# An embedding-sum recommendation tower on one core: two tables moved from one-hot lookup to gathers, the last chunk split in two

## The chip, the cores and the metric

The kernel runs on one NeuronCore of a Trainium2 chip. The metric is device time in microseconds of one execution, lower is better. The engines are PE (matrix), DVE (vector), ACT (scalar), POOL (here only the issuer of gathers) and SP (the issuer of all other DMAs).

## The reference, cut to what matters

39 embedding tables of 64 columns are looked up for a batch of 2048, and the 39 rows of each sample are summed. The outer product of that sum with itself goes through a 4096 x 256 matrix, then with 16 dense features through a three-layer MLP.

```
e = stack([tbl_f[ids[:, f]] for f in range(39)], axis=1)     # 2048 x 39 x 64
s = sum(e, axis=1)                                           # 2048 x 64
z = (s[:, :, None] * s[:, None, :]).reshape(2048, 4096) @ p_weight   # 4096 x 256
h = concatenate([z, dense_ctx], axis=1)                      # 2048 x 272
h = maximum(h @ W_top1 + b_top1, 0)                          # 512
h = maximum(h @ W_top2 + b_top2, 0)                          # 256
y = h @ W_top3                                               # 2048 x 1
```

17 tables have 1000 rows, 12 have 1250, 7 have 12500 and 3 have 125000.

## The kernel before

**Two ways to look up.** "Hot" tables (N_HOT = 24: all 17 of 1000 rows, 7 of the 1250-row ones) are looked up by matmul: a table is cut in blocks of 125 rows (8 or 10 blocks), a one-hot of the ids is built for each block, and PE adds table block x one-hot into acc_ps, a tile of 4 banks of 512 columns of the batch. "Cold" tables (COLD = 15) are gathered: POOL issues one indirect DMA per table and tile of 128 samples, 16 tiles in all, into six slots of `gathered`; DVE sums a tile over its tables (sum_tile, L517 on) into cold_sum, which frees the slot.

**Passes and visits.** The batch is done in two passes of 1024 samples (PASS_CHUNKS = 2 chunks of CB = 512 columns). Each pass visits every hot table, so there are 48 visits. A visit has 4 or 5 groups of two blocks; a group is 4 matmuls of 125 x 512 (2 blocks x 2 chunks), so 16 or 20 per visit. The rows of a table are split into a rounded and a residual half (high on ACT L379, low on DVE L483). One-hots are built by DVE straight from the ids (build, L493) or by ACT from a coded form of them (extract, L387) that DVE makes one visit ahead (encode, L503). on_act says which group is whose: ACT has 2 or 3 of a visit, by parity. Four slots of one-hots lie between builders and PE.

**After the lookups** of a pass, fold(c) (PE, L670 on) adds the lower half of acc_ps onto the upper and the four tiles of cold_sum, so that bank c of acc_ps holds the sums s of chunk c twice. ACT copies it to s_sb (copy_sum, L414), SP stores it to DRAM twice (store_sum, L262) and loads it back in rotations (load_windows, L274): nine loads of two windows (the last of one) for each chunk, in 4 slots, two DMAs each. DVE multiplies s by each window (product, L567, three buffers), 17 steps per chunk, and PE multiplies each product with a tile of pair weights (outer_step, L735, fp32, two matmuls of 512 columns that the trace shows as four passes). The pair weights are 17 tiles that SP loads as two halves (pair_tiles, L257 and L258) and DVE adds (pair_weights, L534). Then come hidden1 (L691, L701), hidden2 (L709) and output (L717), with ACT's relus (L400) and copies between.

**Order around the change.** It is written out by hand. Chunks 0 and 1 are done inside the visits of the second pass: from visit OUTER_FIRST[c] on, 9 visits take STRIDE = 2 steps each (OUTER_FIRST = 27 and 39). Chunks 2 and 3 come after the last visit. SP's queue runs through `for v in range(3, VISITS)`: load_ids(v), which waits until DVE has built visit v - 3, load_table(v + 1), then, at N_HOT - 4 <= v < N_HOT + 4, two pair tiles each, the last pair tile at v = N_HOT + 4, and then windows_of_visit: at v = OUTER_FIRST[c] + 1 the store of the sum and the first eight window DMAs. DVE waits for all pair tiles at the end of visit OUTER_FIRST[0] - 1:

```
                if v == OUTER_FIRST[0] - 1:
                    dve.wait_ge(pair_w_landed, 16 * 2 * (PAIR_TILES // 2 + 1))
                    for k in range(3):
                        pair_weights(k)
```

Instructions of an engine run in the order written; a wait holds up all that is behind it on that engine, a DMA issue on SP's queue included. In the tail the order on PE is fold(2), MLP(1), outer(2), hidden1(2), fold(3), hidden2(2), output(2), outer(3), MLP(3).

## Time and profile before

| | us |
|---|---|
| median of 3 runs | 450.19 |
| lowest, highest | 448.76, 456.54 |
| the profiled execution | 447.36 |
| its span, first to last instruction | 445.6 |

The profile is of one execution. Its page gives busy time by engine, the chain of work that ended last, groups of instructions by line, and DMA issues; the trace behind it gives timelines, waits and busy time by stretch. The chain that ended last has PE with 63% of the span, DVE 17%, ACT 9%, DMA 5%. PE's lookups (L661) are 25% of it and the outer steps (L735) 22%. A row of a timeline is: start, length, engine, line, operation, output <- inputs, shapes, count, and in brackets the idle time before it with what ended it.

### The profile page before, as it was taken

What the parts mean: (1) busy time and instruction counts of PE and PEld (TensorE: products, weight loads), DVE (VectorE), ACT (ScalarE), POOL (GpSimd) and SP (SyncE); (2) the same over time, 40 slices, a digit from 0 to 9 for tenths busy, and PEclk for the clock granted to TensorE, in tenths of its full rate; (3) what the DMA queues carried; (4) which work ended last, traced back from release to release, by engine and by line L of the source; (5) the groups of instructions that cost most, each with busy time, mean ns of one, the idle gap of its engine ahead of it and who ended that gap; (6) DMA issues with size and microseconds to landing.
All of it is one profiled execution on the core that took longest, in us unless ns stands there. A gap on an engine that the chain in (4) does not pass through costs nothing.

```text
span 445.6 us, 4285 instructions
## 1 busy us (share of the span) xinstructions
PE 395.4 (89%) x1288; PEld 237.5 (53%) x1288; DVE 295.3 (66%) x478; ACT 258.1 (58%) x203; POOL 258.0 (58%) x244
## 2 busy tenths in 40 slices
PE   0787997876887868999998999999999999999997
PEld 0565765655665654656664547566664344434442
DVE  3999899888888658999860657968741366025400
ACT  2399798996889956678666578556633100210022
POOL 6777777787787777778777777777770000000000
PEclk9999899999999969999999999999999999999999
DMA  7545477546776898994441697672118440089000
GB/s 169 154 151 132 117 154 167 141 125 177 197 205 202 208 228 206 251 209 99 114 116 35 138 228 172 147 175 52 24 38 196 100 118 0 0 192 219 15 0 0
DMA packets 37789, 59.83 MB, mean 134 GB/s; under 512 B 11180, under 2 KB 14210, under 8 KB 37702
## 3 DMA queue, kind: packets, MB, share of 16 engines
q1 hardware_dynamic: 30086, 51.68, 45.6%
q0 software_dynamic: 7680, 7.88, 9.2%
q8 instruction: 10, 0.16, 0.2%
q14 instruction: 13, 0.11, 0.1%
HBM read 58.25 MB, written 1.16 MB: 133 GB/s over the span
## 4 chain that ended last, share of the span: by engine, by line
PE 63%; DVE 17%; ACT 9%; DMA 5%; issue 4%; SPq 2%; DVEq 0%; ACTq 0%
PE acc_ps L661 25%; PE z_ps L735 22%; DVE onehot L493 9%; ACT onehot L387 7%; PE h_ps L709 5%; PE z_ps L701 3%; PE h_ps L701 3%; DVE codes L503 2%; DVE cold_sum L520 2%; DMA ids_bc<-ids_rows 2%; DVE halves L483 1%; DMA s_rows<-s_sb 1%; ACT halves L379 1%; PE acc_ps L717 1%; SPq L274 1%
## 5 line engine op out<-in xcount | busy, mean ns | idle before, releaser
L361 POOL DMA_INDIRECT gathered<-in_tbl,index x240 | 257.8, 1074 | 75.1 <-issue 72.8
L661 PE MATMUL acc_ps<-onehot,halves 125*128 125x512 f32 x824 | 212.9, 411 | 47.0 <-DVE onehot L493 29.3
L387 ACT ACTIVATE onehot<-codes 125x2048 fp32r<-125x2048 int16 (+1 forms) x110 | 206.7, 1907 | 57.2 <-PE acc_ps L661 49.9
L661 PEld LDWEIGHTS acc_ps<-onehot,halves 125*128 125x128 f32 x824 | 155.7, 193 | 103.3 <-issue 49.9
L493 DVE TENSOR_SCALAR onehot<-ids_bc,code_sb 125x1024 fp32r<-125x1024 int16 x184 | 127.4, 746 | 18.9 <-PE acc_ps L661 18.4
L735 PE MATMUL z_ps<-prod,wa 128*128 128x512 f32 x256 | 113.0, 593 | 0.7 <-DVE prod L567 0.7
L567 DVE TENSOR_TENSOR prod<-acc_ps,win 128x512 f32<-128x512 f32 x68 | 45.5, 685 | 58.5 <-DMA win<-s_rows 31.2
L735 PEld LDWEIGHTS z_ps<-prod,wa 128*128 128x128 f32 x256 | 48.4, 189 | 56.4 <-issue 54.7
L503 DVE TENSOR_SCALAR codes<-ids_bc,mask_sb 125x1024 int16<-125x1024 int16 x94 | 42.9, 497 | 39.2 <-ACT onehot L387 26.8
L379 ACT ACTIVATE halves<-stage 125x512 fp32r<-125x512 f32 (+1 forms) x48 | 31.0, 645 | 14.8 <-DMA stage<-in_tbl 14.7
L419 ACT ACTIVATE late<-z_ps 128x512 f32<-128x512 f32 x8 | 4.3, 596 | 55.8 <-PE z_ps L738 55.8
L483 DVE TENSOR_TENSOR halves<-stage,halves 125x512 fp32r<-125x512 f32 (+1 forms) x48 | 34.4, 719 | 2.9 <-ACT halves L379 2.6
L400 ACT ACTIVATE late<-h_ps,b_sb 128x512 f32<-128x512 f32 x16 | 11.0, 687 | 33.8 <-PE h_ps L709 21.2
L520 DVE TENSOR_REDUCE cold_sum<-gathered 128x64 f32<-128x960 f32 x16 | 29.4, 1839 | 0.1
L709 PE MATMUL h_ps<-late,w_sb 128*128 128x512 f32 x64 | 28.1, 592 | 0.0
L709 PEld LDWEIGHTS h_ps<-late,w_sb 128*128 128x128 f32 x64 | 12.1, 190 | 14.4 <-issue 14.4
L701 PE MATMUL z_ps<-late,w_sb 128*128 128x512 f32 x32 | 15.9, 618 | 0.0
L701 PE MATMUL h_ps<-late,w_sb 128*128 128x512 f32 x32 | 14.8, 605 | 0.1
L400 ACT ACTIVATE late<-z_ps,b_sb 128x512 f32<-128x512 f32 x8 | 5.5, 688 | 13.2 <-PE z_ps L701 13.2
L701 PEld LDWEIGHTS h_ps<-late,w_sb 128*128 128x128 f32 x32 | 5.7, 189 | 7.4 <-issue 6.0
L701 PEld LDWEIGHTS z_ps<-late,w_sb 128*128 128x128 f32 x32 | 5.4, 189 | 5.8 <-issue 5.8
L717 PE MATMUL acc_ps<-late,w_sb 128*1 128x512 f32 x16 | 7.5, 591 | 0.0
(37 smaller groups left out, 67.7 us busy)
## 6 DMA issues: line engine op xcount, KB each, us to landing
win<-s_rows SPq DMA_DIRECT2D x64, 256.0 KB, 5.7
ids_bc<-ids_rows SPq DMA_DIRECT2D x47, 256.0 KB, 4.0
stage<-in_tbl SPq DMA_DIRECT2D x48, 240.0 KB
gathered<-in_tbl,index POOLq DMA_INDIRECT x240, 3.3
wa<-in_pair_a SPq DMA_DIRECT2D x8, 256.0 KB, 4.3
late<-in_pair_b SPq DMA_DIRECT2D x8, 256.0 KB, 4.9
s_rows<-s_sb SPq DMA_DIRECT2D x4, 256.0 KB, 3.1
w_sb<-in_W_top SPq DMA_DIRECT2D x2, 512.0 KB, 7.5
```

The costliest lines, as they stand in the source:

```text
L361: nc.gpsimd.indirect_dma_start(out=gathered[:, t % GATHER_SLOTS, g, :], out_offset=None, in_=tables[f], in_offset=bass.IndirectOffsetOnAxi ...
L379: nc.scalar.activation(hi, rows, ACT.Copy).then_inc(high_ready, 1)
L387: nc.scalar.activation(onehot[0:ROWS_P, n % SLOTS, :], code.bitcast(u16) if g in (0, 3) else code, ACT.Relu, bias=EXTREME[g], scale=-1.0 i ...
L483: nc.vector.tensor_tensor(lo, rows, hi.bitcast(fp32), ALU.subtract).then_inc(low_ready, 1)
L493: last = nc.vector.tensor_scalar(onehot[0:ROWS_P, n % SLOTS, i * WIDTH:(i + 1) * WIDTH], ids_bc[0:ROWS_P, v % IDS, :] if v else ids_first[ ...
L503: last = nc.vector.tensor_scalar(codes[0:ROWS_P, v % CODES, i * WIDTH:(i + 1) * WIDTH], ids_bc[0:ROWS_P, v % IDS, :], mask_sb[0:ROWS_P, i: ...
L520: nc.vector.tensor_reduce(cold_sum[:, t, 0, :], gathered[:, slot, :, :].rearrange("p g e -> p e g"), AX.X, ALU.add).then_inc(slot_free, 1)
L567: nc.vector.tensor_tensor(prod[:, n % PRODS, :], acc_ps[:, c, :], win[:, w % WIN_SLOTS, k % WINDOWS, :], ALU.mult)\
L661: last = nc.tensor.matmul(acc_ps[:, s * PASS_CHUNKS + a, :], halves[0:ROWS_P, v % HALVES, block_row(g, i), :], onehot[0:ROWS_P, n % SLOTS, ...
L701: last = nc.tensor.matmul((h_ps, z_ps)[m // 2][:, m % 2, :], w1_sb[:, k, m * P:(m + 1) * P], z_sb[:, k, :], start=False, stop=k == 1)
L709: last = nc.tensor.matmul(h_ps[:, m, :], w2_sb[:, k, m * P:(m + 1) * P], h1_sb[:, k, :], start=k == 0, stop=k == 3)
L735: last = nc.tensor.matmul(z_ps[:, m, :], wa[:, k, columns], prod[:, n % PRODS, :], start=k == 0, stop=False)
```

## The change

Four parts:

1. Two tables of 1250 rows go from hot to cold: N_MID 7 to 5, so 22 hot and 17 cold tables. 44 visits instead of 48, 17 gathers per tile instead of 15.
2. The first outer product starts at the third visit of the second pass (OUTER_FIRST N_HOT + 2 for N_HOT + 3) and the second at N_HOT + 13 (for N_HOT + 15). Pair tiles are still loaded at N_HOT - 4 to N_HOT + 4. The visits at which DVE sums gathered tiles are a list now, and stand before the products of the visit.
3. The last chunk of 512 columns becomes two parts of 256 (PARTS = 5, PART_WIDTH). Both come from bank 3 of the accumulator; the fifth part's sums go to bank 0. Its own fold, store, windows, 17 steps and MLP.
4. fold(3) stands before hidden1(2); fold(4) stands between hidden1(3) and hidden2(3).

```diff
-N_SMALL, N_MID = 17, 7
+N_SMALL, N_MID = 17, 5
...
-OUTER_FIRST = (N_HOT + 3, N_HOT + 15)
+PARTS = 5
+ACC_BANK = (0, 1, 2, 3, 3)
+ACC_COLUMN = (0, 0, 0, 0, CB // 2)
+SUM_BANK = (0, 1, 2, 3, 0)
+PART_WIDTH = (CB, CB, CB, CB // 2, CB // 2)
+PART_TILES = [sum(PART_WIDTH[:c]) // P for c in range(PARTS + 1)]
+
+OUTER_FIRST = (N_HOT + 2, N_HOT + 13)
 STRIDE = 2
+SUM_VISITS = (7, 12, 17, 21, N_HOT + 2, N_HOT + 5, N_HOT + 8, N_HOT + 10, N_HOT + 14, N_HOT + 17, N_HOT + 20)
...
-                    sp.dma_start(win[half * EMB:(half + 1) * EMB, w % WIN_SLOTS, 0:count, :],
-                                 bass.AP(s_rows, (c * COPIES * EMB + first) * CB, [[CB, EMB], [CB, count], [1, CB]]))\
+                    sp.dma_start(win[half * EMB:(half + 1) * EMB, w % WIN_SLOTS, 0:count, 0:PART_WIDTH[c]],
+                                 bass.AP(s_rows, (c * COPIES * EMB + first) * CB,
+                                         [[CB, EMB], [CB, count], [1, PART_WIDTH[c]]]))\
                         .then_inc(win_landed[w % WIN_SLOTS], 16)
...
-                if v < N_HOT and v % 6 == 5:
-                    sum_tile(v // 6)
+                if v in SUM_VISITS:
+                    sum_tile(SUM_VISITS.index(v))
...
-                if v >= N_HOT and (v - N_HOT) % 3 == 2:
-                    sum_tile(4 + (v - N_HOT) // 3)
-            for c in range(PASS_CHUNKS, CHUNKS):
+            sum_tile(11)
+            for c in range(PASS_CHUNKS, PARTS):
                 for k in range(STEPS):
-                    product(c, k)
-                    if c == 2 and k % 5 == 4:
-                        sum_tile(12 + k // 5)
+                    multiply(c, k)
                     if k == 4:
                         dense_parts(c)
-                if c == 2:
-                    sum_tile(TILES - 1)
+                    if c == 2 and k in (10, PAIR_TILES):
+                        sum_tile(12 if k == 10 else 13)
+                    if c == 3 and k in (8, PAIR_TILES):
+                        sum_tile(14 if k == 8 else 15)
...
             def fold(c):
-                pe.wait_ge(acc_copied, c + 1)
+                bank, at, width = SUM_BANK[c], ACC_COLUMN[c], PART_WIDTH[c]
+                pe.wait_ge(acc_copied, ACC_BANK[c] + 1)
+                if c == PARTS - 1:
+                    pe.wait_ge(y_copied, 1)
...
-            for k in range(STEPS):
-                outer_step(2, k)
-            hidden1(2)
-            fold(3)
-            hidden2(2)
-            output(2)
-            for k in range(STEPS):
-                outer_step(3, k)
-            hidden1(3)
-            hidden2(3)
-            output(3)
+            for c in range(PASS_CHUNKS, PARTS):
+                for k in range(STEPS):
+                    outer_step(c, k)
+                if c == 2:
+                    fold(3)
+                hidden1(c)
+                if c == 3:
+                    fold(4)
+                hidden2(c)
+                output(c)
```

The functions of PE, ACT, DVE and SP that work on a chunk take its width and bank from the new tuples in the same way, and the order on ACT follows that on PE (copy_sum(3) before hidden1(2), copy_sum(4) between hidden1(3) and hidden2(3)).

SP's queue at the start of the second pass, around the last pair tile. Before (late and wa are the halves of the pair tiles, 128x256 the last one; ids_bc the ids of a visit, stage a table):

```order
L251 DMA ids_bc<-ids_rows 128x1024
L241 DMA stage<-in_tbl 120x512
L241 DMA stage<-in_tbl 5x512
L257 DMA wa<-in_pair_a 128x256
L258 DMA late<-in_pair_b 128x256
L326 DMA w1d_four<-w1d_parts 16x512 x4
L262 DMA s_rows<-s_sb 64x2x512
L274 DMA win<-s_rows 64x1024 x8
L251 DMA ids_bc<-ids_rows 128x1024
```

And now:

```order
L270 DMA s_rows<-s_sb 64x2x512
L283 DMA win<-s_rows 64x1024 x8
L259 DMA ids_bc<-ids_rows 128x1024
L249 DMA stage<-in_tbl 120x512
L249 DMA stage<-in_tbl 5x512
L265 DMA wa<-in_pair_a 128x256
L266 DMA late<-in_pair_b 128x256
L337 DMA w1d_four<-w1d_parts 16x512 x4
L283 DMA win<-s_rows 64x1024 x2
```

The last pair tile stood before the store and the windows and now stands behind them.

DVE at the same place, from the visit that ends with the first weight sums (wa) to the first products. Before, those are visits 26 and 27:

```order
L503 TENSOR_SCALAR codes<-ids_bc,mask_sb 125x1024 x2
L493 TENSOR_SCALAR onehot<-ids_bc,code_sb 125x1024 x4
L483 TENSOR_TENSOR halves<-stage,halves 125x8x64
L534 TENSOR_TENSOR wa<-wa,late 64x256
L534 TENSOR_TENSOR wa<-wa,late 128x256 x2
L520 TENSOR_REDUCE cold_sum<-gathered 128x64
L523 COPY cold_sum<-cold_sum 128x64
L503 TENSOR_SCALAR codes<-ids_bc,mask_sb 125x1024 x2
L493 TENSOR_SCALAR onehot<-ids_bc,code_sb 125x1024 x2
L483 TENSOR_TENSOR halves<-stage,halves 125x8x64
L567 TENSOR_TENSOR prod<-acc_ps,win 128x512
```

Now, visits 23 and 24:

```order
L520 TENSOR_SCALAR codes<-ids_bc,mask_sb 125x1024 x2
L510 TENSOR_SCALAR onehot<-ids_bc,code_sb 125x1024 x2
L500 TENSOR_TENSOR halves<-stage,halves 125x8x64
L551 TENSOR_TENSOR wa<-wa,late 64x256
L551 TENSOR_TENSOR wa<-wa,late 128x256 x2
L520 TENSOR_SCALAR codes<-ids_bc,mask_sb 125x1024 x2
L510 TENSOR_SCALAR onehot<-ids_bc,code_sb 125x1024 x4
L500 TENSOR_TENSOR halves<-stage,halves 125x8x64
L537 TENSOR_REDUCE cold_sum<-gathered 128x64
L540 COPY cold_sum<-cold_sum 128x64
L586 TENSOR_TENSOR prod<-acc_ps,win 128x512
```

The first weight sums, and the wait in front of them, stand behind the second visit of the pass instead of the third.

PE in the tail, from the end of an outer product to the next. Before, from chunk 2 to chunk 3:

```order
L738 MATMUL z_ps<-prod_last,w_last 128x512 x2
L691 MATMUL h_ps<-dense_sb,w1d_sb 128x512 x2
L701 MATMUL h_ps<-late,w_sb 128x512 x4
L691 MATMUL z_ps<-dense_sb,w1d_sb 128x512
L701 MATMUL z_ps<-late,w_sb 128x512 x2
L691 MATMUL z_ps<-dense_sb,w1d_sb 128x512
L701 MATMUL z_ps<-late,w_sb 128x512 x2
L673 MATMUL acc_ps<-acc_sb,fold_sb 128x512
L678 MATMUL acc_ps<-eye_sb,cold_sum 128x128 x4
L709 MATMUL h_ps<-late,w_sb 128x512 x8
L717 MATMUL acc_ps<-late,w_sb 1x512 x2
L735 MATMUL z_ps<-prod,wa 128x512 x32
```

Now, from the fourth part to the fifth:

```order
L762 MATMUL z_ps<-prod_last,w_last 128x256 x2
L713 MATMUL h_ps<-dense_sb,w1d_sb 128x256 x2
L723 MATMUL h_ps<-late,w_sb 128x256 x4
L713 MATMUL z_ps<-dense_sb,w1d_sb 128x256
L723 MATMUL z_ps<-late,w_sb 128x256 x2
L713 MATMUL z_ps<-dense_sb,w1d_sb 128x256
L723 MATMUL z_ps<-late,w_sb 128x256 x2
L693 MATMUL acc_ps<-acc_sb,fold_sb 128x256
L699 MATMUL acc_ps<-eye_sb,cold_sum 128x128 x2
L732 MATMUL h_ps<-late,w_sb 128x256 x8
L740 MATMUL acc_ps<-late,w_sb 1x256 x2
L759 MATMUL z_ps<-prod,wa 128x256 x32
```

Between the fold, from which the next windows come, and the next outer product stand the same ten matmuls, at half the width.

## Rows read from the trace of the kernel before

**Rows 1.** The page: the span, and busy time of each engine

```profile
span 445.6 us, 4285 instructions
...
PE 395.4 (89%) x1288; PEld 237.5 (53%) x1288; DVE 295.3 (66%) x478; ACT 258.1 (58%) x203; POOL 258.0 (58%) x244
```

**Rows 2.** By stage: busy us of PE, PEld, DVE, ACT, POOL; PEclk, DMA share, GB/s

```profile
20.00:60.00 40.00, 34.24 (x136) 26.11 (x137) 36.98 (x61) 34.69 (x25) 31.16 (x30) 0.96 0.46 129
...
340.00:380.00 40.00, 39.97 (x95) 16.88 (x94) 21.18 (x29) 3.78 (x7) 0.00 (x0) 1.00 0.39 90
```

**Rows 3.** Timeline of PE around the start of the second pass: start, us

```profile
145.79 1.05 PE L678 MATMUL acc_ps<-eye_sb,cold_sum 128*128 128x128 f32 x8
...
151.97 3.91 PE L661 MATMUL acc_ps<-onehot,halves 125*128 125x512 f32 x16 [1.30 <-DVE onehot L493]
...
159.42 6.37 PE L661 MATMUL acc_ps<-onehot,halves 125*128 125x512 f32 x16 [3.55 <-DVE onehot L493]
```

**Rows 4.** The chain that ended last, 174 to 182 us: start, us, what

```profile
174.74 3.44 PE z_ps L735 x8
178.17 3.65 PE acc_ps L661 x16
```

**Rows 5.** Timeline of PE in the first pass, visits of 10-block tables

```profile
116.37 4.78 PE L661 MATMUL acc_ps<-onehot,halves 125*128 125x512 f32 x20 [0.29 <-DVE onehot L493]
...
128.04 4.80 PE L661 MATMUL acc_ps<-onehot,halves 125*128 125x512 f32 x20 [0.29 <-DVE onehot L493]
```

**Rows 6.** Timeline of ACT at the start of the second pass

```profile
145.19 0.62 ACT L379 ACTIVATE halves<-stage 125x512 fp32r<-125x512 f32 x1
```

**Rows 7.** Timeline of SP's DMA issues at the start of the second pass

```profile
146.81 0.43 SPq L258 DMA_DIRECT2D late<-in_pair_b  x1
...
152.24 0.68 SPq L262 DMA_DIRECT2D s_rows<-s_sb  x1
155.41 4.98 SPq L274 DMA_DIRECT2D win<-s_rows  x8
160.49 0.53 SPq L251 DMA_DIRECT2D ids_bc<-ids_rows  x1
```

**Rows 8.** Timeline of DVE at the start of the second pass

```profile
153.77 1.28 DVE L534 TENSOR_TENSOR wa<-wa,late 64x256 f32<-64x256 f32 x3
...
168.49 0.88 DVE L503 TENSOR_SCALAR codes<-ids_bc,mask_sb 125x1024 int16<-125x1024 int16 x2 [6.29 <-DMA ids_bc<-ids_rows]
169.29 2.74 DVE L493 TENSOR_SCALAR onehot<-ids_bc,code_sb 125x1024 fp32r<-125x1024 int16 x4
```

**Rows 9.** DMA issues: transfer, queue, count, KB each, median us to landing

```profile
gathered<-in_tbl,index POOLq DMA_INDIRECT x240, 3.3
wa<-in_pair_a SPq DMA_DIRECT2D x8, 256.0 KB, 4.3
...
w_sb<-in_W_top SPq DMA_DIRECT2D x2, 512.0 KB, 7.5
```

**Rows 10.** The same columns for one stretch behind the wait at 159

```profile
160.00:162.00 2.00, 2.00 (x6) 1.61 (x5) 1.76 (x4) 0.18 (x1) 1.70 (x2) 0.50 1.01 247
```

**Rows 11.** All transfers into tile win, from issue to landing

```profile
DMA to landing us min/median/max: 2.5/5.4/9.6
```

**Rows 12.** Timeline of PE in the tail

```profile
386.15 1.02 PE L673 MATMUL acc_ps<-acc_sb,fold_sb 128*128 128x512 f32 x2
...
387.90 7.03 PE L709 MATMUL h_ps<-late,w_sb 128*128 128x512 f32 x16
...
397.41 27.70 PE L735 MATMUL z_ps<-prod,wa 128*128 128x512 f32 x64 [0.67 <-DVE prod L567]
...
425.51 0.73 PE L691 MATMUL h_ps<-dense_sb,w1d_sb 64*128 64x512 f32 x2
```

**Rows 13.** The page's groups: the gathers on POOL, busy, mean, idle before

```profile
L361 POOL DMA_INDIRECT gathered<-in_tbl,index x240 | 257.8, 1074 | 75.1 <-issue 72.8
```

123 lines of the change are left out of this document (68 added, 55 removed).

## The prediction

> **What bounds the kernel now.** I read the page's busy shares first, then busy time by stage, then each engine's timeline where the stages change, then the DMA issues. PE is busy 89% of the span and no other engine above 66% [rows 1], but that average hides two regimes. In the first pass over the tables PE is busy 34.24 of 40 us, DVE 36.98 and ACT 34.69; in the tail PE is busy 39.97 of 40 [rows 2]. So the first pass is bound by the builders of one-hots, DVE and ACT together: there a table costs what they need for it. From the second pass on PE sets the time, except in one hole at the start of that pass: between 151.97 and 174.74 PE does three lookups of 16 matmuls and two outer steps, with waits between, where the steady state is 3.65 and 3.44 us for a visit's lookup and steps [rows 3, 4].
>
> I number visits from the pass's start: r0 is the first of pass 2 (visit 24 before, 22 after), r4 the fifth.
>
> **Term 1, first pass, -11.7 us.** Two visits of 10-block tables go, one even and one odd. A pair of such visits lasts from 116.37 to 128.04, 11.67 us [rows 5]. Four tiles of gathered rows are still summed in this pass (visits 7, 12, 17, 21 for 5, 11, 17, 23), so nothing comes back. That tile 3 has landed by visit 21 follows from the gather rate under term 5.
>
> **Term 2, second pass, -9.1 us.** The same two tables are 2 x 20 lookup matmuls. Here PE is the bound, and 16 of them take 3.65 us on the chain [rows 4], 0.228 each, so 40 take 9.1. The outer products that ran in these visits do not go, they run in the others.
>
> **Term 3, start of pass 2, +11.5 us.** This is where the change costs. DVE waits, at the end of the visit before the first outer product, until all 17 tiles of pair weights have landed. That visit moves from r2 to r1 with OUTER_FIRST. SyncE loads the last tile at r4 in both kernels. The store of the sum and the first eight window loads are issued one iteration after OUTER_FIRST: at r4, behind that tile, before; at r3, ahead of it, now. So the last tile is now queued behind the windows, and behind DVE waits everything for r2: its one-hots, the first products, and with them PE.
>
> By the rows, on the clock of the kernel before:
> - fold(0) ends at 145.79 + 1.05 = 146.8 [rows 3]. ACT is free at 145.19 + 0.62 = 145.8 [rows 6], waits for it and copies in 0.6: 147.5.
> - The store takes from 152.24 to 155.41, 3.2 [rows 7]: 150.7. Eight window issues last 4.98: 155.8. Then come load_ids (0.53), two table loads and the pair tile's own two issues, at 0.43 each [rows 7]: 158.0.
> - Landing: the load behind the same eight windows before, ids at 160.49, let DVE go on at 168.49, 8.0 us later [rows 7, 8]; the median of the larger pair tiles, issued with no windows ahead, is 4.3 [rows 9]. The queue behind the windows is the same, so I take 7.5: 165.5.
> - DVE then does three weight sums (1.28), the encode (0.88) and the first two halves of a one-hot (half of 2.74) [rows 8]: PE starts r2 at 169.1. It ran out of r1's one-hots at about 152, so it idles 17 us.
> - After an idle of 3.55 us before 159.42 the rows at 160 show a granted clock of 0.50 (the 1.2 GHz level), and 16 lookups took 6.37 us instead of 3.91 [rows 3, 10]. I charge the same once: r2's lookup ends at 175.4, its two outer steps (3.5) at 178.9, r3's lookup and steps at 186.0, r4's lookup at 189.6.
> - Before, the same set (lookups r0 to r4, steps 0 to 3) ended at 174.74 + 3.44 = 178.2 [rows 4]. Loss 11.4 to 11.5.
> Below: the tile lands after 4.3 and no half clock, +6. Above: 9.6, as the longest window load took [rows 11], and the half clock for one visit more, +16.
>
> The rest of this edit is free. The wait for products(0) that it was to bring forward is not reached, since DVE stands at the weights. The sum of tile 4 (2.1) now stands before r2's products, but PE is then still on the slow lookup. For the second outer product everything moves from r15 to r13; its sum is copied at r12, ahead of ACT's relus that wait for PE anyway.
>
> **Term 4, the tail, +4.5 us.** In pieces:
> - The fold of the third chunk goes before the MLP and has two tiles for four. Before: 386.15 to 387.90 and 0.67 idle before 397.41, 2.4 in all [rows 12]; after 0.9: -1.5. The store and windows are then covered by the whole MLP of 17.8 us (425.51 to 443.3) and not by its last 8.8.
> - The last outer product becomes two of half width. 27.7 us are 64 passes of 0.43 [rows 12]; eight passes of 128 columns in a fold took 1.05, 0.13 each with the last one's drain [rows 3], so a pass goes by its columns down to that size, 256 take 0.215, and nothing is gained or lost: 14 + 14. The MLP twice at half width: +0.5 for ACT latencies.
> - One fold more: +0.9.
> - The hand-over of the fifth part. fold(4) stands behind hidden1(3), and only hidden2(3) and output(3) cover it: half of the 8.8 from 387.90 to 396.7 [rows 12], 4.4. At full width the chain from fold to first outer step lasted from 387.9 to 397.41, 9.5. Half width shortens copy, product and bytes, not the round trips: I take 8.0, so +3.6 stand open. Below 0 (all covered), above 5.1 (as at full width).
> - An idle of 3.6 is as long as the one that halved the clock [rows 3, 10], between 0 and 2.5: +1.2. The last copy is shorter: -0.2.
>
> The Trainium skill (page "DMA: Bandwidth & Descriptors", section "Anatomy of one DMA — SWDGE (gpsimd) path") puts about 2.0 us fixed on each DMA plus bytes over 436 GB/s. The store of 256 KB takes 3.2 in the trace [rows 7] against its 2.6. By that rule, as an estimate, half width saves 0.3 on the store and as much on the first windows, the hand-over would be 8.4 and the sum 0.4 more: it speaks against splitting, which pays the fixed part twice.
>
> **Term 5, the gathers, 0.** 32 more, at (257.8 + 72.8)/240 = 1.38 us each [rows 13]: 272 end at about 378, tile 15 is in by 381 (3.3 to landing [rows 9]) and summed by 383. fold(4) stands at about 405 by the sum below. What hides them is PE; without term 3 the margin would be 10 us. The slots come free as before, since tile t-6 is summed long before tile t starts. One MB more of rows over the whole span is nothing to the queues.
>
> **Sum.** 445.6 - 11.7 - 9.1 + 11.5 + 4.5 = 440.8 us of span [rows 1]. The profiled execution is 447.36, 1.8 more than its span: 442.6. The median of the runs shown is 450.19, 2.8 above that execution; carried over, 445.4. I forecast 445, 1.2% less than before, which a measurement of this kernel (about 2%) cannot tell from no change.
>
> **Rivals.**
> A, clearly faster: the pair weights do not stall. If the last tile overtakes the windows in the queue, or DVE's later start is made up elsewhere, term 3 is at most what the hole before already cost, 0: span 429.3, 433.9 on the median's scale. For it: the hole before was 9 us long too, and its end was set by a load behind the same windows. Against: now two visits stand behind the wait instead of one, and the issue at 158 is in the order of the code. Halfway between, +6, gives 439.9.
>
> B, slower: the windows of the two half parts. Before, a window load takes two rows of 512 as one run of 4 KB; now the rows keep their pitch of 512 with 256 used, so each run is 1 KB. A half part moves 2.2 MB in 14.1 us, 156 GB/s. Eight window loads and the ids behind them, 2.4 MB, were issued and in within 13.1 us (155.41 to 168.49), 180 GB/s [rows 7, 8]. Should the rate fall with the run's length to a quarter, 45, each half would take 49 us: span 510. It turns to clearly slower from 106 GB/s, 21 us for each, span 454.6, 459 on the median's scale. Against: w2 has runs of 1 KB, and the two weight loads, 512 KB each, land in 7.5 us in a full queue [rows 9], 70 GB/s for one among several.
> The Trainium skill (same page, "Specifications") sets the floor for line rate at 512 B; by it B costs nothing. No row here shows such window loads alone.
>
> C, the gathers bind the end: at 1.48 us each instead of 1.38, all along, tile 15 is summed at 411, 5 us late: 450 on the median's scale. Against: 22 us of slack at the measured mean, and nothing else new stands in POOL's queue.
>
> **Chances.** Forecast with its own spread (439 to 452) 0.60, A 0.20, in between faster than 441.2 0.05, C 0.05, B 0.10. Of the forecast's share 0.07 lies under 441.2 too. Faster by over 2% 0.32, within 2% 0.58, slower 0.10. The range takes in A's near side and the upper bounds of terms 3 and 4: 432 to 454.
>
> **What would show it.** DVE idle of about 18 us before its first wa sum, released by the load of late or wa, and PE idle of about 17 behind it, granted clock 0.50 after; SyncE issuing the pair tile after eight windows. Two fewer visit pairs: pass 2 begins 11.7 earlier. PE idle of about 3.6 before the fifth part's first step, released by DVE's product and that by its window. The last gather near 378 and nobody waiting for it. Wrong if DVE's first weight sum follows r1 within 10 us (A), or if PE waits for DVE's products all through the two half parts (B).

## The result, and the profile after

| | before | after |
|---|---|---|
| median of the runs (20 each) | 451.78 us | 448.37 us |
| lowest, highest | 448.76, 456.54 | 446.60, 451.13 |
| the profiled execution | 447.36 | 447.50 |
| its span | 445.6 | 445.7 |
| mean granted clock in it | 0.989 | 0.966 |

The ratio of the times is 0.993, with a 95% interval from 0.9905 to 0.9954: 0.7% faster, where 1.2% was forecast. The sign is right, and within 2% as forecast. The two profiled executions don't show even that: their spans are alike. The reason is in the runs of before. They reach from 448.8 to 456.5 us, and the one that was profiled, 447.36, lies below all of them: its trace is that of an unusually fast execution (more on this under the reasons).

First the page of after: the span, busy time by engine, and three groups of instructions (busy us, mean ns of one, then idle time of the engine before them with what ended it).

```profile
span 445.7 us, 4339 instructions
PE 381.2 (86%) x1316; PEld 244.5 (55%) x1316; DVE 281.9 (63%) x467; ACT 239.2 (54%) x199; POOL 285.0 (64%) x276
L372 POOL DMA_INDIRECT gathered<-in_tbl,index x272 | 284.8, 1047 | 84.9 <-issue 82.6
L537 DVE TENSOR_REDUCE cold_sum<-gathered 128x64 f32<-128x1088 f32 x16 | 33.0, 2060 | 0.1
L551 DVE TENSOR_TENSOR wa<-wa,late 128x256 f32<-128x256 f32 (+1 forms) x16 | 6.7, 421 | 20.6 <-DMA late<-in_pair_b 20.5
```

The last line shows in one row what the change costs at the start of the second pass: DVE adds the halves of the pair weights in 6.7 us, and sat idle 20.6 us for them, 20.5 of it until a load of `late` came in. The line above it says that no sum of gathered rows was ever waited for (0.1 us over 16).

The timeline of PE in after, where pass 2 starts and in the tail (start, length, count, and in brackets the idle time before it with what ended it; L678 is the lookup, L759 the outer step, L693 the fold):

```profile
77.79 9.17 PE L678 MATMUL acc_ps<-onehot,halves 125*128 125x512 f32 x32 [2.42 <-DVE onehot L510]
...
131.10 5.50 PE L678 MATMUL acc_ps<-onehot,halves 125*128 125x512 f32 x16 [2.14 <-DVE onehot L510]
...
161.17 6.32 PE L678 MATMUL acc_ps<-onehot,halves 125*128 125x512 f32 x16 [17.34 <-DVE onehot L510]
167.32 3.60 PE L759 MATMUL z_ps<-prod,wa 128*128 128x512 f32 x8
...
290.45 3.70 PE L759 MATMUL z_ps<-prod,wa 128*128 128x512 f32 x8 [1.51 <-DVE prod L586]
...
315.57 3.70 PE L759 MATMUL z_ps<-prod,wa 128*128 128x512 f32 x8 [0.81 <-DVE prod L586]
324.51 1.13 PE L693 MATMUL acc_ps<-acc_sb,fold_sb 128*128 128x512 f32 x2
...
400.27 6.31 PE L759 MATMUL z_ps<-prod,wa 128*128 128x256 f32 x28 [0.50 <-DVE prod L586]
...
419.68 14.05 PE L759 MATMUL z_ps<-prod,wa 128*128 128x256 f32 x64 [2.17 <-DVE prod L586]
```

These rows stand beside [rows 3, 4, 12]. r0 starts at 131.10 for 141.18. In front of r2 PE stood for 17.34 us, where before had 3.55 at the longest in this part. As in the prediction, r0 to r4 are the first five visits of the second pass. From the fifth part's row one reads that 64 passes of 256 columns took 14.05 us, 0.22 each, with 2.17 us of waiting in front.

DVE in after, at the same places (compare [rows 8]):

```profile
157.69 1.21 DVE L551 TENSOR_TENSOR wa<-wa,late 64x256 f32<-64x256 f32 x3 [20.52 <-DMA late<-in_pair_b]
...
406.20 2.02 DVE L537 TENSOR_REDUCE cold_sum<-gathered 128x64 f32<-128x1088 f32 x1
419.11 0.76 DVE L586 TENSOR_TENSOR prod<-acc_ps,win 128x256 f32<-128x256 f32 x2 [10.65 <-DMA win<-s_rows]
```

And SP's queue (compare [rows 7]):

```profile
139.01 0.69 SPq L270 DMA_DIRECT2D s_rows<-s_sb  x1
142.19 4.96 SPq L283 DMA_DIRECT2D win<-s_rows  x8
147.26 0.53 SPq L259 DMA_DIRECT2D ids_bc<-ids_rows  x1
149.05 0.43 SPq L266 DMA_DIRECT2D late<-in_pair_b  x1
...
413.33 0.62 SPq L270 DMA_DIRECT2D s_rows<-s_sb  x1
415.76 12.23 SPq L283 DMA_DIRECT2D win<-s_rows  x18
```

Read upwards from DVE's row: DVE went on at 157.69, the half tile it waited for had been issued at 149.05, behind the store, 3.2 us for that to land, eight windows of 4.96 us, and the ids. From issue to DVE's start it took 8.6 us.

The granted clock behind the pause (window, PE, PEld, DVE, ACT and POOL busy, each but the first with its count; then the granted clock, the DMA share and MB moved):

```profile
160.00:162.00 2.00, 0.83 (x2) 0.76 (x3) 2.00 (x4) 0.00 (x0) 1.70 (x2) 0.50 0.15 26
164.00:166.00 2.00, 2.00 (x6) 1.52 (x5) 1.97 (x5) 0.98 (x1) 1.61 (x2) 0.50 0.20 32
```

After 17.34 us of idle PE ran at 0.50, the 1.2 GHz level ("the half clock" below), and 16 lookup matmuls took 6.32 us, where 3.9 is the full pace; the next outer step was at its full pace (3.60 us for eight).

By stage, from the starts of the rows named:

| stage | before | after | difference | forecast |
|---|---|---|---|---|
| start to r0 | 141.2 | 131.1 | -10.1 | -11.7 |
| r0 to the end of r4's lookup and steps 0 to 3 | 37.0 | 50.4 | +13.4 | +11.5 |
| the rest of pass 2, to fold(2) | 150.9 | 143.0 | -7.9 | -9.1 |
| fold(2) to the end | 116.5 | 121.2 | +4.7 | +4.5 |
| sum | 445.6 | 445.7 | +0.1 | -4.8 |

### The profile page after: what moved, and what is told of

Same layout as the page of the kernel before. It is cut to its first block, busy times and chain, and to the rows that moved or that the text cites. A ratio compares the mean times of both kernels' runs of the same rounds, so it can differ in the third digit from the quotient of the medians.

```text
span 445.7 us, 4339 instructions
## 1 busy us (share of the span) xinstructions
PE 381.2 (86%) x1316; PEld 244.5 (55%) x1316; DVE 281.9 (63%) x467; ACT 239.2 (54%) x199; POOL 285.0 (64%) x276
## 4 chain that ended last, share of the span: by engine, by line
PE 64%; DVE 17%; ACT 7%; DMA 5%; issue 4%; SPq 2%; DVEq 0%; ACTq 0%
PE z_ps L759 24%; PE acc_ps L678 23%; DVE onehot L510 9%; ACT onehot L398 6%; PE h_ps L732 5%; PE z_ps L723 4%; PE h_ps L723 3%; DVE cold_sum L537 3%; DVE codes L520 2%; DMA late<-in_pair_b 2%; PE acc_ps L740 1%; DVE halves L500 1%; DMA s_rows<-s_sb 1%; SPq L283 1%; ACT halves L390 1%
## 5 line engine op out<-in xcount | busy, mean ns | idle before, releaser
L372 POOL DMA_INDIRECT gathered<-in_tbl,index x272 | 284.8, 1047 | 84.9 <-issue 82.6
L678 PE MATMUL acc_ps<-onehot,halves 125*128 125x512 f32 x744 | 197.3, 419 | 56.9 <-DVE onehot L510 39.4
L398 ACT ACTIVATE onehot<-codes 125x2048 fp32r<-125x2048 int16 (+1 forms) x100 | 188.1, 1907 | 79.1 <-PE acc_ps L678 68.5
L678 PEld LDWEIGHTS acc_ps<-onehot,halves 125*128 125x128 f32 x744 | 143.4, 197 | 107.4 <-issue 56.6
L510 DVE TENSOR_SCALAR onehot<-ids_bc,code_sb 125x1024 fp32r<-125x1024 int16 x164 | 113.5, 746 | 18.3 <-PE acc_ps L678 18.0
L759 PE MATMUL z_ps<-prod,wa 128*128 128x512 f32 (+1 forms) x320 | 114.0, 509 | 5.0 <-DVE prod L586 5.0
L586 DVE TENSOR_TENSOR prod<-acc_ps,win 128x512 f32<-128x512 f32 (+1 forms) x85 | 48.0, 580 | 67.9 <-PE z_ps L759 35.4
L759 PEld LDWEIGHTS z_ps<-prod,wa 128*128 128x128 f32 x320 | 60.2, 190 | 51.3 <-issue 42.8
L537 DVE TENSOR_REDUCE cold_sum<-gathered 128x64 f32<-128x1088 f32 x16 | 33.0, 2060 | 0.1
L732 PE MATMUL h_ps<-late,w_sb 128*128 128x512 f32 (+1 forms) x80 | 28.3, 507 | 0.0
L551 DVE TENSOR_TENSOR wa<-wa,late 128x256 f32<-128x256 f32 (+1 forms) x16 | 6.7, 421 | 20.6 <-DMA late<-in_pair_b 20.5
L723 PE MATMUL z_ps<-late,w_sb 128*128 128x512 f32 (+1 forms) x40 | 16.4, 533 | 0.0
L723 PE MATMUL h_ps<-late,w_sb 128*128 128x512 f32 (+1 forms) x40 | 15.1, 520 | 0.1
L411 ACT ACTIVATE late<-z_ps,b_sb 128x512 f32<-128x512 f32 (+1 forms) x10 | 6.0, 602 | 13.5 <-PE z_ps L723 13.5
```

The costliest lines, as they stand in the source:

```text
L372: nc.gpsimd.indirect_dma_start(out=gathered[:, t % GATHER_SLOTS, g, :], out_offset=None, in_=tables[f], in_offset=bass.IndirectOffsetOnAxi ...
L398: nc.scalar.activation(onehot[0:ROWS_P, n % SLOTS, :], code.bitcast(u16) if g in (0, 3) else code, ACT.Relu, bias=EXTREME[g], scale=-1.0 i ...
L510: last = nc.vector.tensor_scalar(onehot[0:ROWS_P, n % SLOTS, i * WIDTH:(i + 1) * WIDTH], ids_bc[0:ROWS_P, v % IDS, :] if v else ids_first[ ...
L537: nc.vector.tensor_reduce(cold_sum[:, t, 0, :], gathered[:, slot, :, :].rearrange("p g e -> p e g"), AX.X, ALU.add).then_inc(slot_free, 1)
L586: nc.vector.tensor_tensor(product, acc_ps[:, SUM_BANK[c], 0:width], win[:, w % WIN_SLOTS, k % WINDOWS, 0:width], ALU.mult).then_inc(prod_r ...
L678: last = nc.tensor.matmul(acc_ps[:, s * PASS_CHUNKS + a, :], halves[0:ROWS_P, v % HALVES, block_row(g, i), :], onehot[0:ROWS_P, n % SLOTS, ...
```

## The experiments

Two theories were to be told apart. Mine: DVE's wait for the last pair tile costs some 10 to 12 us, because the tile stands behind the windows in SP's queue. The rival: whatever stands behind the windows is late, and the hole only changes its name when the pair tile is moved. The other runs weigh the parts of the change one by one, and then what is left. Each ratio is to the kernel before, run beside it on the same chip (its medians there 452.3, 451.3, 451.6 and 452.3), with its 95% interval.

**1. The pair tiles one visit earlier** (after, changed in SP's queue alone):

```diff
-                if N_HOT - 4 <= v < N_HOT + 4:
-                    pair_tiles((v - N_HOT + 4) * 2, 2)
-                if v == N_HOT + 4:
+                if N_HOT - 5 <= v < N_HOT + 3:
+                    pair_tiles((v - N_HOT + 5) * 2, 2)
+                if v == N_HOT + 3:
                     pair_tiles(PAIR_TILES, 1)
```

> The changed kernel with every pair tile loaded one visit earlier, so that the last one is issued ahead of the store of the sum and the first eight windows. My theory (the 17.3 us pause of PE at the start of pass 2 is DVE's wait for that one tile, queued behind 2 MB of windows): the wait goes from 20.5 us to under 2, the visit r2 starts near 141 instead of 161, and the next thing that is late is the ids load still behind the windows, as in the kernel before; from the start of r0 to the end of r4's lookup 37 us instead of 50.5, so about 13 us less than the changed kernel: 435, ratio to the kernel before 0.963. Rival (anything behind the windows holds the pass up, the tile is only the first of them): the wait moves to the ids of r4 or to the first window and 5 us or less are won: 443 or more, ratio 0.98 or more.

Measured: 438.32 us, ratio 0.971 [0.963, 0.980], 10.1 us less than after, where 13 were expected and at most 5 by the rival. From r0 to the end of r4's lookup it is 37.9 us (37 expected), 12.5 less than in after; some 3 us were lost ahead of r0, which starts at 134.2 here and at 131.1 in after. The timelines of DVE and PE in it:

```profile
140.77 1.22 DVE L552 TENSOR_TENSOR wa<-wa,late 64x256 f32<-64x256 f32 x3 [1.23 <-DMA late<-in_pair_b]
...
157.30 0.88 DVE L521 TENSOR_SCALAR codes<-ids_bc,mask_sb 125x1024 int16<-125x1024 int16 x2 [4.84 <-DMA ids_bc<-ids_rows]
```

```profile
159.65 5.50 PE L679 MATMUL acc_ps<-onehot,halves 125*128 125x512 f32 x16 [4.08 <-DVE onehot L511]
```

The wait of 20.52 us is 1.23 now: the pause is the pair tile's. The rival is half right: the ids of r4, queued behind the same windows, now hold DVE 4.84 us and PE 4.08, much as the ids of r5 did in before (6.29, [rows 8]), and the lookup behind that hole is at the half clock again (5.50 for 16).

**2. The first outer product one visit earlier, alone, in the kernel before:**

```diff
-OUTER_FIRST = (N_HOT + 3, N_HOT + 15)
+OUTER_FIRST = (N_HOT + 2, N_HOT + 15)
```

> The kernel before with one number changed: the first outer product from the second pass's third visit (N_HOT + 2), nothing else. My theory: this alone makes the pause; from the start of r0 to the end of r4's lookup 50 us instead of 37, so 12 to 13 us slower than before: 464, ratio 1.027. Rival (the pause needs the 17 gathers per tile or the sums that stand before the products in the changed kernel): within 3 us of before, ratio 0.994 to 1.007.

Measured: 469.52 us, ratio 1.042 [1.035, 1.049]. DVE and PE in it:

```profile
166.41 1.22 DVE L534 TENSOR_TENSOR wa<-wa,late 64x256 f32<-64x256 f32 x3 [20.34 <-DMA late<-in_pair_b]
...
284.51 0.88 DVE L503 TENSOR_SCALAR codes<-ids_bc,mask_sb 125x1024 int16<-125x1024 int16 x2 [7.11 <-DMA ids_bc<-ids_rows]
```

```profile
169.89 5.91 PE L661 MATMUL acc_ps<-onehot,halves 125*128 125x512 f32 x16 [18.03 <-DVE onehot L493]
...
286.87 5.47 PE L661 MATMUL acc_ps<-onehot,halves 125*128 125x512 f32 x16 [5.89 <-DVE onehot L493]
```

The same pause, 18.03 us on PE, in a kernel in which nothing else is changed. From r0 to the end of r4 it is 49.1 us in it, 12.1 more than in the profile of before (and 8.0 more than in a second profile of before, see experiment 9). The run is some 17 us slower, more than that and more than the 12 to 13 expected; part of the rest is the second hole at 284.51, which the kernel before has not: with the first product a visit earlier and the second where it was, its store and windows are issued late, and the ids of a visit stand behind them. After moves both products and has no such hole. So this run confirms the mechanism, puts its size at 8 to 12 us, and over-states its price in after.

**3. The split of the last chunk and the fold order, alone** (after with 24 one-hot tables, both products and all sums of tiles where before has them):

```diff
-N_SMALL, N_MID = 17, 5
+N_SMALL, N_MID = 17, 7
...
-OUTER_FIRST = (N_HOT + 2, N_HOT + 13)
+OUTER_FIRST = (N_HOT + 3, N_HOT + 15)
-SUM_VISITS = (7, 12, 17, 21, N_HOT + 2, N_HOT + 5, N_HOT + 8, N_HOT + 10, N_HOT + 14, N_HOT + 17, N_HOT + 20)
+SUM_VISITS = (5, 11, 17, 23, N_HOT + 2, N_HOT + 5, N_HOT + 8, N_HOT + 11, N_HOT + 14, N_HOT + 17, N_HOT + 20)
```

and in pass 2 sum_tile stands behind the visit's products again.

> The last chunk in two parts and the folds in front, with 24 hot tables, the outer products at N_HOT + 3 and N_HOT + 15 and the sums after the products, all as before. My theory: term 4 alone; the tail from the end of the second outer product is 121 us instead of 116.5, of which PE waits 2 to 3.5 for the fifth part's first product: 4.5 us slower than before, 456, ratio 1.010. Rival (the split pays for itself, because shorter instructions drain sooner): ratio 1.000 or less. Rival B of the prediction (1 KB runs make the half parts DMA bound): ratio 1.02 or more.

Measured: 457.66 us, ratio 1.015 [1.009, 1.022]. The medians differ by 5.4 us, and the interval stands for 4 to 10. From fold(2) to the end it is 120.5 us in its profile, 4.0 more than in that of before. The row in front of the fifth part:

```profile
426.59 14.05 PE L761 MATMUL z_ps<-prod,wa 128*128 128x256 f32 x64 [2.28 <-DVE prod L586]
```

The rival, that the split pays for itself, is refuted. The split and the fold order by themselves cost about what term 4 said, with 2.28 us in front of the fifth part instead of 3.6.

**4. Both loads out of the way:** experiment 1, and the ids of r4 and the table of r5 issued before the windows.

```diff
-                load_ids(v)
-                if v + 1 < VISITS:
-                    load_table(v + 1)
+                if v != OUTER_FIRST[0] + 2:
+                    load_ids(v)
+                    if v + 1 < VISITS:
+                        load_table(v + 1)
+                if v == OUTER_FIRST[0] + 1:
+                    load_ids(v + 1)
+                    load_table(v + 2)
```

> As e1_pair_ahead, and also the ids and the table of r4 and r5 (one iteration of SyncE's queue) ahead of the store and the windows. If each pause is set by the first small load behind the windows, this takes away the second one too: the visit r3 does not wait, the next wait is for the ids of r5, whose issue stands behind the window gated by the second product; r0 to the end of r4's lookup 32 to 34 us, 3 to 5 us less than e1_pair_ahead: 431, ratio 0.955. If the queue of 2 MB is what counts and not the order, it equals e1_pair_ahead within 1 us.

Measured: 433.18 us, ratio 0.964 [0.955, 0.972]. PE in it, at r2, behind r4, at fold(2) and at its end:

```profile
145.20 5.29 PE L683 MATMUL acc_ps<-onehot,halves 125*128 125x512 f32 x16 [1.72 <-DVE onehot L515]
...
164.50 3.60 PE L764 MATMUL z_ps<-prod,wa 128*128 128x512 f32 x8
...
307.56 1.13 PE L698 MATMUL acc_ps<-acc_sb,fold_sb 128*128 128x512 f32 x2
...
402.93 15.74 PE L764 MATMUL z_ps<-prod,wa 128*128 128x256 f32 x64 [2.34 <-DVE prod L591]
```

r0 starts at 132.33, and the lookup of r4 ends at 164.50: with r0 to r4 at 32.2 us the hole is all but gone (50.4 in after, 37.0 in before). It is 5.1 us less than in experiment 1 by the medians: the order of the loads decides, and not that 2 MB stand in the queue. The last row has the half clock that term 4 allowed for: 15.74 us for work that took 14.05 in after, behind an idle of 2.34 us (2.17 in after).

**5. What is left of the edit priced as free:** experiment 4 with pass 2's sums of tiles behind the products, as in the kernel before.

```diff
-                if v in SUM_VISITS:
+                if v in SUM_VISITS and v < N_HOT:
                     sum_tile(SUM_VISITS.index(v))
...
+                if v in SUM_VISITS and v >= N_HOT:
+                    sum_tile(SUM_VISITS.index(v))
```

> e4_pair_ids_ahead with DVE's sums of gathered tiles behind the products of their visit in the second pass, as in the kernel before. In e4_pair_ids_ahead PE waits 1.51 and 0.81 us for products behind a sum in two 10-block visits. My theory (this part, which I had priced at nothing, costs 1 to 2 us): both waits go, of which 0.7 come back as a wait for one-hots, as in the kernel before: 1 to 2 us less than e4_pair_ids_ahead, 431.5 to 432. Rival (the waits only move, DVE is the bound in these visits): the same within 0.5 us.

Measured: 431.05 us, ratio 0.957 [0.952, 0.963], 2.1 less than experiment 4 (run on another chip), with intervals that overlap. The timelines say more. The two waits in front of outer steps are gone, and one of 0.86 us in front of a lookup has come:

```profile
162.85 3.60 PE L766 MATMUL z_ps<-prod,wa 128*128 128x512 f32 x8
...
274.60 4.79 PE L685 MATMUL acc_ps<-onehot,halves 125*128 125x512 f32 x20 [0.86 <-DVE onehot L515]
...
304.12 1.12 PE L700 MATMUL acc_ps<-acc_sb,fold_sb 128*128 128x512 f32 x2
```

From the outer step behind r4 to fold(2) it is 304.12 - 162.85 = 141.3 us here and 307.56 - 164.50 = 143.1 in experiment 4. This stretch hardly scatters: 143.0 to 143.1 in all five profiles that have the sums in front (after and experiments 1, 4, 6 and 7), 141.3 in both that have them behind (experiments 5 and 8). So this part of the edit costs 1.8 us, and the rival, that the waits only move, is refuted.

**6. The hand-over of the fifth part:** experiment 4 with fold(4) and its copy in front of hidden1(3), and tiles 14 and 15 summed behind steps 5 and 11 of the fourth part.

```diff
-                if c == 2:
-                    fold(3)
+                if c in (2, 3):
+                    fold(c + 1)
                 hidden1(c)
-                if c == 3:
-                    fold(4)
```

> e4_pair_ids_ahead with fold(4) in front of hidden1(3) instead of behind it, and the sums of tiles 14 and 15 at steps 5 and 11 of the fourth part. My theory (the hand-over to the fifth part lasts about 7 us and only 4.7 cover it): the wait of 2.3 us before the fifth part goes, 9.5 us cover it now; an extra 0.5 us wait behind the second sum; 2 to 3 us less than e4_pair_ids_ahead, 430.5. Rival (tile 15 is not in by then, the gathers bind): PE waits for the sum before the fold and the time is the same or more.

Measured: 431.75 us, ratio 0.955 [0.952, 0.958], 1.4 less than experiment 4, which by the medians is not clear of noise. From fold(2) to the end it is 119.7 us, for 123.0 in experiment 4; 1.7 of these 3.3 are the half clock of its last row, which did not come here. The wait of 2.34 before the fifth part is gone, and a quarter of it is back in the fourth, whose waits behind the sums that were moved there rose from 0.49 to 1.11:

```profile
384.25 5.45 PE L762 MATMUL z_ps<-prod,wa 128*128 128x256 f32 x24 [0.70 <-DVE prod L589]
390.11 3.72 PE L762 MATMUL z_ps<-prod,wa 128*128 128x256 f32 x16 [0.41 <-DVE prod L589]
```

**7. The last chunk whole again:** experiment 4 with PARTS = 4, fold(3) behind hidden1(2), and tiles 13 to 15 summed behind chunk 2's steps.

```diff
-PARTS = 5
+PARTS = 4
...
-PART_WIDTH = (CB, CB, CB, CB // 2, CB // 2)
+PART_WIDTH = (CB, CB, CB, CB)
...
+                if c == 2:
+                    for t in (13, 14, 15):
+                        sum_tile(t)
```

> e4_pair_ids_ahead with the last chunk whole and its fold behind hidden1(2), as in the kernel before, but with 17 gathers per tile. Split without need: the tail gets 4.5 us shorter, 428.7. Split needed because of the gathers: the last gather is issued near 374, tile 15 is in by 377 and summed by 379, fold(3) would be due at 365: PE waits 14 us less the 4.5, so 8 to 10 us more than e4_pair_ids_ahead, 442.

Measured: 437.57 us, ratio 0.968 [0.963, 0.974], 4.4 more than experiment 4, where 8 to 10 were expected: the wait is 9 us and not 14. PE waits for the last tile of gathered rows, by way of DVE's sum:

```profile
376.05 2.08 PE L701 MATMUL acc_ps<-eye_sb,cold_sum 128*128 128x128 f32 x8 [9.02 <-DVE cold_sum L543]
```

```profile
373.80 1.97 DVE L540 TENSOR_REDUCE cold_sum<-gathered 128x64 f32<-128x1088 f32 x1 [14.02 <-DMA gathered<-in_tbl,index]
```

So the split costs some 4 to 5 us in a kernel of 24 one-hot tables (experiment 3), and saves 4.4 in one of 22 without the pause: it puts off the fold that needs the last tile. In after itself no run tests it. There fold(2) stands 15.9 us later than here (324.51 for 308.63), so by an estimate from these rows a whole last chunk would have needed tile 15 at about 367.0 + 15.9 = 383, when it had long been summed (376.0 here): with the pause in place the split bought nothing.

**8. Both together:** experiments 5 and 6 in one kernel.

> e6_sums_behind and e7_fold4_ahead together. If their gains are on the path one behind the other they add: 3 to 5 us less than e4_pair_ids_ahead, 429, ratio to the kernel before 0.95. If the gathers bind the end by then, only half of it.

Measured: 429.59 us (426.41 to 431.87), ratio 0.951 [0.945, 0.957]. It is the fastest of all, 22 us below before and 19 below after, and 3.6 below experiment 4, as expected (3 to 5).

**9. The kernel before, unchanged,** to see how far a second profile of it lies from the first.

> The kernel before, once more and unchanged, to see how far the one execution that the forecast was worked out from stands for its runs. Its profiled execution was 447.36 us at a mean granted clock of 0.989, the runs have a median near 451. If the difference is the half clock that other executions meet oftener, the runs' clocks lie at 0.975 to 0.985 and the times rise as they fall. If it is something else, clocks are at 0.989 with times near 451.

Measured: 452.54 us over 10 runs (447.96 to 456.97), ratio 0.9995 [0.995, 1.004]. Its granted clocks lie between 0.966 and 0.989, with a median of 0.981. Its profile has a span of 450.2, 4.6 more than the first. In the hole of pass 2 it has these rows, beside the first profile's [rows 3]:

```profile
160.23 3.88 PE L661 MATMUL acc_ps<-onehot,halves 125*128 125x512 f32 x16 [3.38 <-DVE onehot L493]
...
173.12 6.72 PE L661 MATMUL acc_ps<-onehot,halves 125*128 125x512 f32 x16 [5.57 <-DVE onehot L493]
```

From r0 to the end of steps 2 and 3 it is 41.1 us here, 40.9 in experiment 3, which has the same order there, and 37.0 in the first profile. These 4.1 us are most of the 4.6. In the first profile the slow lookup (2.5 us over the full pace) was r3's, and PE waited for r4's one-hots behind it anyway, since DVE stood at the ids of r5 until 168.49 [rows 8]; it cost nothing there. Here r3's lookup kept its pace and r4's was slow by 2.8 us, behind that wait, where nothing covers it. The other 1.2 us are the ids: DVE went on 28.5 us behind the start of r0, where the first profile has 27.3.

**10. The kernel before with r5's ids and r6's table in front of the pair tile, the store and the windows at r4** (the diff of experiment 4 on the kernel before).

> The kernel before (24 hot tables, first outer product at N_HOT + 3, last chunk whole) with one iteration's ids and table issued ahead of the store and the first eight windows. Its pass 2 then has no wait for the ids: from r0 to the end of r4's lookup and steps 29 to 31 us instead of 37, ratio 0.983 to 0.988. Beside e4_pair_ids_ahead, which has the same order of loads, it shows what the tables and the split are worth without the pause: by terms 1, 2 and 4 16 us (e10 at 444 against 433); with sums of 17 tables and more half clock in the first pass, as seen after the prediction, 11 to 13.

Measured: 452.05 us, ratio 1.003 [0.9998, 1.006]: no gain, a miss. From r0 to the end of steps 2 and 3 it is 39.1 us, where 29 to 31 were expected. SP's queue and DVE in it:

```profile
156.89 0.35 SPq L251 DMA_DIRECT2D ids_bc<-ids_rows  x1
...
158.56 0.43 SPq L258 DMA_DIRECT2D late<-in_pair_b  x1
...
161.59 0.68 SPq L262 DMA_DIRECT2D s_rows<-s_sb  x1
```

```profile
162.62 1.21 DVE L538 TENSOR_TENSOR wa<-wa,late 64x256 f32<-64x256 f32 x3 [5.20 <-DMA late<-in_pair_b]
```

load_ids(r5) brings its own wait with it: the buffer is free when DVE has built r2, at 156.89, and everything behind it on SP, the last pair tile and the store, stood until then. The store went out at 161.59, 16.7 us behind the start of r0 (144.86), where the first profile of before has 152.24 [rows 7], 11.1 behind it.

**11. The same loads between the store and the windows:**

```diff
                     store_sum(c)
+                    if c == 0:
+                        load_ids(v + 1)
+                        load_table(v + 2)
                     for q in range(WIN_SLOTS):
```

> e10_before_ids_ahead put the ids of r5 in front of everything; their issue waits for DVE's visit r2, so the last pair tile and the store stood behind that wait and came 10 us later: nothing won. Here the same loads stand behind the pair tile and the store and in front of the windows, where the wait is over when the store has landed. If order alone decides: the pair weights are in as before, the windows start 2 us later, the ids of r5 land some 6 us earlier; r0 to the end of r4's lookup and steps 33 instead of 37 us, 3 to 5 us less than before, ratio 0.990 to 0.993. If the 2 MB of windows is what holds DVE at its first product anyway: ratio 0.997 to 1.003.

Measured: 446.93 us (444.52 to 449.04), ratio 0.988 [0.981, 0.995]. There the ids' wait lies beside the store's own round trip: the store went out at 153.11, the ids at 154.09, the windows at 156.57, 3.5 us behind the store, where before has 3.2. PE in it:

```profile
160.11 3.91 PE L665 MATMUL acc_ps<-onehot,halves 125*128 125x512 f32 x16 [3.38 <-DVE onehot L497]
...
176.35 3.12 PE L665 MATMUL acc_ps<-onehot,halves 125*128 125x512 f32 x12 [1.81 <-DVE onehot L497]
```

From r0 to the end of steps 2 and 3 it is 32.5 us (33 expected), as in experiment 4. No lookup in it is at the half clock, which in the second profile of before took 2.8 us, so a part of the gain may be that of a lucky execution. These two kernels, 24 tables without the hole and 22 tables with the split and without the hole, differ by 446.9 - 433.2 = 13.7 us: that is what the tables and the split are worth when no hole is in the way. Terms 1, 2 and 4 say 16.3; with what they measured below (9.5, 7.9 and 4.7) it is 12.7.

## Why the prediction was right or wrong

**What bounds it** was right. The first pass gained by the builders' time for two visits, the second by PE's time for two lookups, and no late transfer held PE up but in the one hole and, as forecast, in front of the fifth part.

**Term 3, the pause at the start of pass 2 (forecast +11.5, measured +13.4 between the two profiles, 9.3 to 9.5 against the two others with the order of before): right.** Experiment 1 takes it away and gains 10.1 us, experiment 2 puts it alone into before, where this stage grows by 8.0 to 12.1 us. Step by step: DVE was to wait about 18 us for the weights, it was 20.52; PE was to idle 17, it was 17.34; the last tile was to take 7.5 to land, it took 8.6; the lookup behind it was to run at the half clock in 6.37, it took 6.32. What the step left out: the lookup of r0 also stood at the half clock (5.50 us for 16, an idle of 2.14 before it), so fold(0) came 1.6 us later. In four of the seven profiles of kernels with 22 tables r0 kept its pace. The hole that it replaces was 37.0 us in one execution and 41.1 in another, so 11.5 lies in the middle of what the profiles tell.

**Term 1 (forecast -11.7, measured -10.1) was mis-sized** by an item that was priced at nothing and by half-clock rows. The sums of a tile take 2.06 us for 17 tables and 1.83 for 15, and four of them lie in the first pass where DVE is a bound: 0.9 us, an estimate from these means. "So nothing comes back" holds for their number, not for their length. In after, two lookup stretches of 32 matmuls in pass 1 took 9.16 and 9.17 us behind idles like the 2.42 at 77.79, where the first profile of before has one such stretch. Over seven profiles of kernels with 22 tables r0 starts between 129.6 and 134.2, and over six with 24 between 140.5 and 144.9: on the means, 132.4 and 141.9, the term is -9.5. The lookup rows of the first pass, without its first visit, lie 2.7 us over the full pace in the mean of the seven and 1.9 in the mean of the six. With the 0.9 of the sums that is 1.7 of the 2.2 that are missing.

**Term 2 (forecast -9.1, measured -7.9) was right but for the edit called free.** "The rest of this edit is free" was argued for tile 4 alone. Of the sums that stand before the products, two made PE wait later in the pass, 1.51 us at 290.45 and 0.81 at 315.57, where there is no pause to hide in. Experiment 5 moves them back: both waits go, one of 0.86 comes, and the stretch is 1.8 us shorter. Without them the term is 7.9 + 1.8 = 9.7, for the 9.1 forecast. DVE in after shows how the sum comes to stand in the way of the product that PE waits for:

```profile
287.49 2.08 DVE L537 TENSOR_REDUCE cold_sum<-gathered 128x64 f32<-128x1088 f32 x1
...
289.71 1.28 DVE L586 TENSOR_TENSOR prod<-acc_ps,win 128x512 f32<-128x512 f32 x2
```

(PE's outer steps at 290.45 start when the first of these two products is done.)

**Term 4, the tail (forecast +4.5, measured +4.7; experiment 3 alone +5.4 on the medians) was right as a sum, and its pieces less so.** The fifth part waited 2.17 us and not 3.6: from the end of fold(4) to its first step it took 7 us, where I had taken 8.0. A wait of 0.50 in the fourth part, behind the sum of tile 14, was not priced, nor one of 0.4 in fold(2), behind the sum of tile 11. The half clock charged at 1.2 us did not come in the profile of after and came in that of experiment 4, at 1.7: an item that is there in some executions.

The Trainium skill's rule for one transfer (page "DMA: Bandwidth & Descriptors", section "Anatomy of one DMA — SWDGE (gpsimd) path"), 2.0 us and bytes over 436 GB/s, was weighed here. At half width it gives 2.3 us for the store of 128 KB. From 413.33 to 415.76, where the windows behind it were issued, it is 2.4 us, against 3.2 for the store of 256 KB: half the bytes took off a quarter, so most of the time was paid again. The half store agrees with the rule; at full width it gave 2.6 for those 3.2, too little. The Trainium skill gives it there for transfers that GpSimd issues, and these are SyncE's.

**Term 5, the gathers (forecast 0): right.** The last is issued at 369.17 for the 378 forecast, and no sum waits for one. That split and gathers belong together was not said: experiment 7 shows that without the split, once the pause is gone, PE waits 9.02 us for the last tile.

**Rivals.** A (no pause) is refuted by the row of 20.52 us; the version that it describes exists as experiments 1 and 4, at 438.3 and 433.2 where A's sum was 433.9. B (slow transfers of the half parts' windows) is refuted: 14.05 us for the fifth part is PE's own pace. C (gathers bind the end) is refuted.

**Where the 4.8 us went.** The forecast of the span was 440.8, and it is 445.7. Of the 4.9 between, 1.6 are term 1, 1.9 term 3, 1.2 term 2 and 0.2 term 4. But most of it is the execution that was profiled: that of before lay 4.4 us under the median of its 20 runs, that of after 0.9. On the medians the change brought -3.4 us for the -4.8 of the sum, so the terms missed by 1.4.

**The step that failed** is one made twice: work of DVE that was priced at nothing. In term 1, "so nothing comes back" left out that four sums in the first pass are longer by 0.9 us in all. In term 2, "The rest of this edit is free" was checked at tile 4 only, and the sums in front of the products cost 1.8 us later in the pass. Together they are 2.7 us, more than the 1.4 that are missing. That the sum missed by so little is luck in part: term 3 was worked out against a hole of 37.0 us, and two other profiles with that order have 41, which gives some 2 us back. The rest of the distance from 445 to 448.4 is the base, 1.6 us (the median of three runs was 450.19, that of 20 is 451.78), and rounding, 0.4.

Why the profiled execution of before was fast: over 29 executions of before the time falls as the mean granted clock rises (correlation -0.74; 0.008 of clock go with 2.0 us), and this one had 0.989 where the median is 0.981. Experiment 9 shows the place for the second profile: nearly all of its 4.6 us lie in the hole of pass 2, 2.8 as a half-clock lookup that nothing covered and 1.2 as ids that came later. Whether the other executions differ from the first at the same place is not shown.

## What to carry to other kernels

When a wait is moved one step earlier, look at what it waits for in the queue that issues it, and move that too: here a half tile of 128 KB behind two MB of windows took back 10 of the 13.5 us that the rest of the change brought, and the pair tiles and one visit's ids and table, issued earlier, gained 15. A small load goes in front of a burst only at a point where its own wait has been met, best in the shadow of a round trip that must pass anyway (experiments 10 and 11: the same two loads, 0 and 5 us).

An edit called free needs its cover named at each place where it acts, not at the first. And before stages of one profile are summed into a forecast, the profiled run's place among its timed runs has to be known, since one that escaped the usual half-clock stretches makes every change look worse than it is. Where a slow stretch falls counts too: one that lies in front of a wait for something else costs nothing.

## What the runs showed of the hardware that was not expected

Behind idles of little over two us TensorE is at the 1.2 GHz level in some executions and not in others. The rows of the same kind in the timelines of PE, of the kernel before in its first profile and in its second (32 lookup matmuls, 7.93 us at the 2.4 GHz level):

```profile
44.10 9.16 PE L661 MATMUL acc_ps<-onehot,halves 125*128 125x512 f32 x32 [2.20 <-DVE onehot L493]
73.76 7.93 PE L661 MATMUL acc_ps<-onehot,halves 125*128 125x512 f32 x32 [2.60 <-DVE onehot L493]
```

```profile
43.68 7.94 PE L661 MATMUL acc_ps<-onehot,halves 125*128 125x512 f32 x32 [2.29 <-DVE onehot L493]
...
71.81 9.16 PE L661 MATMUL acc_ps<-onehot,halves 125*128 125x512 f32 x32 [2.21 <-DVE onehot L493]
```

2.20 us of idle went with 1.23 us of clock lost at one place, 2.60 with nothing at another, and in the second profile of the same kernel the first place is spared and the other is not. Longer idles do no better as a rule: 3.38 us in front of a lookup of the second profile left it at full pace (3.88 us for 16, experiment 9), 3.55 in the first did not (6.37, [rows 3]). Nor are shorter ones safe: in experiments 5 and 7 the lookup of r2 stands behind 1.21 us of idle each, and took 3.89 us in one and 5.51 in the other. I had taken the loss as a charge that comes with idles of 3.5 us and more. By these rows the length of the last idle does not decide it; what does is not shown. It is where a part of the scatter of before's times comes from.

A window load with runs of 1 KB landed in 2.8 us in the median (128 KB), a full one with runs of 4 KB in 4.6 (256 KB). The two differ in size as well as in the length of the runs, so this is no price for short runs; it shows that here they were not slow enough to matter, as the fifth part's 14.05 us at PE's own pace does.
